# Four column tiles for the scores of one step of an attention kernel

**Profile.** The page is one execution under the profiler, slowest core; times in us unless marked ns, Lnnn a source line. Parts: engine busy times, 40 slices in busy tenths (PEclk is TensorE's granted clock), DMA queues, the critical chain, the costliest instruction groups (busy, mean ns, idle before and its releaser), DMA issues.

```text
span 3192.0 us, 86493 instructions
## 1 busy us (share of the span) xinstructions
PE 3035.6 (95%) x37325; PEld 1229.2 (39%) x37325; DVE 2561.6 (80%) x2466; ACT 2377.4 (74%) x4610; POOL 812.7 (25%) x698
## 2 busy tenths in 40 slices
PE   4799999999999999999999999999999999999984
PEld 3122222223443444444444444444444444444431
DVE  6888889888877888888888888888888888888841
ACT  0078888887777777777877777777777787777783
POOL 1212232223223122222122222212222212223123
PEclk7589999999999999999999999999999999999997
DMA  5422223344443454443545343445444354534211
GB/s 168 113 62 56 77 80 82 93 90 107 106 76 90 93 111 100 106 80 81 114 90 112 94 94 90 89 93 111 102 104 83 87 104 91 113 94 83 58 31 36
DMA packets 166009, 291.11 MB, mean 91 GB/s; under 512 B 36727, under 2 KB 67083, under 8 KB 165478
## 3 DMA queue, kind: packets, MB, share of 16 engines
q1 hardware_dynamic: 165628, 285.59, 40.0%
HBM read 193.17 MB, written 92.31 MB: 89 GB/s over the span
## 4 chain that ended last, share of the span: by engine, by line
PE 85%; DVE 6%; ACT 4%; issue 2%; SPq 1%; DMA 1%; POOL 0%; ACTq 0%; POOLq 0%; DVEq 0%
PE acc L872 27%; PE sc L841 26%; PE ring L852 23%; PE sc L812 5%; DVE mx L1256 4%; ACT probs L963 4%; PE sc L809 2%; PE ring L822 2%; PE ring L832 0%; ACT ctx_t L995 0%; SPq L489 0%; DVE xhat L1233 0%; DMA res_sb<-resid 0%; SPq L599 0%; DMA xt<-rest_t 0%
## 5 line engine op out<-in xcount | busy, mean ns | idle before, releaser
L1256 DVE TENSOR_REDUCE mx<-ring 128x1 f32<-128x1024 f32 x2048 | 2424.9, 1218 | 475.0 <-PE ring L852 465.9
L963 ACT ACTIVATE probs<-sc 128x512 f32<-128x512 f32 x4096 | 2149.3, 603 | 545.0 <-PE sc L841 540.5
L852 PE MATMUL ring<-k_aug,q_aug 96*32 96x512 bf16 (+1 forms) x13696 | 1582.9, 382 | 33.9 <-DVE mx L1256 20.4
L841 PE MATMUL sc<-q_aug,k_aug 99*32 99x512 bf16 (+1 forms) x13696 | 1545.3, 380 | 31.6 <-ACT probs L963 23.0
L872 PE MATMUL acc<-probs,v_sb 128*32 128x512 f32 x8192 | 1075.5, 595 | 3.8 <-ACT ctx_t L995 3.7
L841 PEld LDWEIGHTS sc<-q_aug,k_aug 99*32 99x32 bf16 (+1 forms) x13696 | 429.9, 95 | 892.7 <-ACT probs L963 548.7
L852 PEld LDWEIGHTS ring<-k_aug,q_aug 96*32 96x32 bf16 (+1 forms) x13696 | 427.7, 96 | 581.6 <-DVE mx L1256 301.8
L872 PEld LDWEIGHTS acc<-probs,v_sb 128*32 128x32 f32 x8192 | 244.9, 110 | 220.7 <-issue 73.3
L1038 POOL TENSOR_TENSOR ctx_t<-ctx_t,rden_b 128x2048 f32<-128x2048 f32 x32 | 145.7, 4553 | 675.1 <-DMA rden_b<-rdens 675.1
L430 POOL CAST msp<-mx 128x32 bf16<-128x32 f32 x64 | 13.4, 210 | 1185.0 <-DVE mx L1256 1185.0
L981 ACT ACTIVATE q<-sc,w_a 128x512 f32<-128x512 f32 x110 | 75.6, 687 | 45.2 <-PE sc L812 43.6
(11 more groups left out here) (114 smaller groups left out, 929.1 us busy)
## 6 DMA issues: line engine op xcount, KB each, us to landing
k_aug<-parts_k SPq DMA_DIRECT2D x300, 128.0 KB
q_aug<-parts_q SPq DMA_DIRECT2D x300, 128.0 KB
parts_k<-ksp SPq DMA_DIRECT2D x32, 768.0 KB, 4.5
parts_q<-qsp SPq DMA_DIRECT2D x32, 768.0 KB, 3.6
xv<-xt SPq DMA_DIRECT2D x32, 512.0 KB, 5.5
res_sb<-resid SPq DMA_DIRECT2D x32, 512.0 KB, 6.8
rden_b<-rdens SPq DMA_DIRECT2D x256, 64.0 KB, 2.3
xk<-xt SPq DMA_DIRECT2D x31, 512.0 KB, 3.8
```

What stands on the lines that cost most here:

```text
L841: last = pe.matmul(bank[m, :], k_aug[rows, g % 2, h, 128 * kc + m.start:128 * kc + m.stop], q_aug[rows, g % 2, h, 512 * qh:512 * qh + 512] ...
L852: last = pe.matmul(region[m, half, :], q_aug[rows, par, h, 128 * qb + m.start:128 * qb + m.stop], k_aug[rows, par, h, 512 * half:512 * hal ...
L963: act.activation(probs[:, n % PRING, score_head(g, j), :], bank, ACT.Exp).then_inc(s["exp_done"], 1)
L1256: dve.tensor_reduce(mx[:, u // 32, u % 32 // 4, h:h + 1], region, AX.XY, ALU.max).then_inc(free, 1)
```

**Timings so far.**

| | before |
|---|---|
| median of 3 runs | 3197.09 us (3196.0 to 3197.45) |
| profiled execution: time / span | 3194.48 us / 3192.0 us |
| busy, share of the span | PE 95%, DVE 80%, ACT 74%, POOL 25% |
| chain that ended last, by engine | PE 85%, DVE 6%, ACT 4% |
| mean granted TensorE clock | 0.974 |
| 691 to 793 us (step 6): busy | PE 101.39, DVE 79.55, ACT 76.16 of 102 us |
| 793 to 888 us (most of step 7): busy | PE 94.96, DVE 77.71, ACT 74.56 of 95 us |

**Task.**

```python
x = x + attention(layernorm(x), ...)      # 16 heads of 8 features
x = x + cell(layernorm(x), ...)           # 6 nodes
# in each node, and in the first layer alike:
scores = jnp.einsum('bqhd,bkhd->bhqk', qh, kh) / sqrt(dh)
attn = jax.nn.softmax(scores, axis=-1)
ctx = jnp.einsum('bhqk,bkhd->bqhd', attn, vh)
```

**Modification.**

`column_tiles` gets the step beside as a second argument, and gives one tile of 128 columns only if both are paired. In step 6 each score is issued as four matmuls of 51 rows by 32 columns in place of one of 51 by 128. The special order of that step goes: a score and a half of a maximum take turns there too, as in all other steps.

```diff
@@ score
-                for m in column_tiles(g):
+                for m in column_tiles(g, g + 1):
                     last = pe.matmul(bank[m, :], k_aug[rows, g % 2, h, 128 * kc + m.start:128 * kc + m.stop],
                                      q_aug[rows, g % 2, h, 512 * qh:512 * qh + 512], start=True, stop=True)
@@ max_scores
-                for m in column_tiles(g + 1):
+                for m in column_tiles(g + 1, g + 1):
@@
-            def column_tiles(step):
-
-                if paired(step):
+            def column_tiles(step, beside):
+
+                if paired(step) and paired(beside):
                     return [slice(0, 128)]
                 return [slice(32 * c, 32 * c + 32) for c in range(4)]
@@ body
-                        if paired(g) and not paired(g + 1):
-                            for k in range(2):
-                                score(g, pair, n, 2 * half + k)
-                            for k in range(2):
-                                max_scores(g, pair, 2 * n + half, k)
-                            continue
                         for k in range(2):
                             if has_b(g):
                                 score(g, pair, n, 2 * half + k)
                             if has_max(g):
                                 max_scores(g, pair, 2 * n + half, k)
```

**After the run.** The kernel now needs 0.63% more time.

The kernel takes 3215.74 us (median of 4 runs, 3213.35 to 3217.48) against 3196.91 us for the kernel before (4 runs): the ratio is 1.0063, 95% interval 1.005 to 1.0076. It is slower by 18.8 us. The profiled execution spans 3211.6 us against 3192.0 us.

The account below looks back on a forecast made before the run. TensorE was taken to bound the one touched step; eight changes of rows lengthen each of 32 slots by 0.58 us, 18 us in all, giving 3215 us, between 3202 and 3226, with 0.76 for slower by over 0.2%.

Parts of the forecast that it names:

- TensorE bounds the step: Seventh paired step, about 691 to 793 us: TensorE busy for nearly all of it, VectorE and ScalarE for about three quarters.
- a change of rows alone costs about 0.1 us: V's projection into 51-row scores, width 128 on both sides: scores start 0.11 us after the projection's stream ends.
- each score becomes a pass of its own: In that step's slots, pairing goes: scores alternate with passes of maxima, eight passes and a product, 2.60 us without changes.
- The slot was forecast at 3.44 us: One slot of that step: 2.60 us plus eight row changes at 0.105 us gives 3.44 us, against 2.86 before.
- The sum, 32 slots at 0.58 us or 18 us for the step: Each of the step's 32 slots takes 0.58 us more, 18 us in all, with no slack elsewhere to absorb it.
- The way to the other side: In that step, 32-column tiles pass from 51 to 96 rows without a drain: slot 2.60 us, kernel 3189 us; faster 0.17.

**Why the prediction was right.**

The main cause of the 18.8 us: in step 6, the only one of 32 that the change touches, scores of 51 rows and maxima of 96 take turns. So they change the height of TensorE's tiles (51 rows fit into one half of the array, 96 do not) eight times in a slot where it was four times, and each change costs 0.11 us of an engine that has none to spare. With scores of 96 rows in the same order and the same column tiles (taken from the next step's queries and keys, so that the kernel computes something else), passes (512 columns streamed through the array) start 0.22 us apart in place of 0.33, the slot falls from 3.48 to 2.59 us, and the kernel takes 3193.43 us, where the kernel before took 3194.41 us beside it. Eight changes at 0.11 us are 0.88 us; 3.48 less 2.59 is 0.89. The order of the matmuls changed alone, with scores of 128 columns, took 3215.35 us; the narrow tiles alone, in the order of before, took 3197.43 us.

Against the kernel before, the changes of height are not all of it. A plain slot, with four scores, four halves of maxima and one product with V, grew by 0.62 us (2.86 to 3.48). The four added changes make 0.44 of them; the other 0.18 are put down to a pass of 0.22 us that the first two scores shared before and no longer share. This split is an estimate from the rows: no run lost the pairs and kept four changes.

- That TensorE bounds the step, so that a longer slot comes out whole, held: it is busy for 123.6 of 123.8 us, while ScalarE and VectorE are busy for 84.5 and 81.3.
- That a change of rows alone costs about 0.1 us, read from V's projection (128 columns, 128 rows) running into a score (128 columns, 51 rows), was the step that decided between slower and faster. It held for tiles of 32 columns: 0.33 us from score to maxima and from maxima to score, 0.22 us where both have full height. The Trainium skill, page TensorEngine Tiling (Array Packing), section Tiling Modes, states that a change of the tiling mode, not just of the tile, drains TensorE, and lists modes of 128 and of 64 rows with the same 32 columns as different ones. The trace agrees that such a change costs time, 0.11 us each.
- Whether the 0.11 us is a drain or the loading of weights that can no longer run ahead was not separated. In the changed kernel weights are loaded only as their matmul starts; in steps of one height the load starts 0.21 us ahead.
- That each score becomes a pass of its own held, but in a plain slot only the first two had shared a pass before. With one height throughout, eight unpaired passes fit in a slot of 2.59 us, less than the 2.86 us of before with its one shared pass and four changes.
- The slot was forecast at 3.44 us (eight passes and a product, 2.60 us, and eight changes at 0.105 us) and is 3.48.
- The sum, 32 slots at 0.58 us or 18 us for the step, was too low: the step grew by 22.0 us. The seven slots with a projection or transposes in their midst grew by 0.88 to 0.89 us (4.51 to 5.40 for a projection of queries or keys, product to product), the other 25 by 0.62 to 0.69, most of them by 0.63. The forecast took one difference for all 32. In a plain slot of the kernel before, the second two scores start one after the other, since the later one waits for ScalarE; after a projection they start together, and there is more to lose.
- That the whole time came out within 1 us of the forecast is partly luck. The interval of its growth, 16 to 24 us, holds the 18 us that were forecast and the 22.0 us of the step alike.
- The way to the other side, tiles of 32 columns that pass from 51 to 96 rows without a drain, with 8 us saved, needed the change of rows to cost nothing, and it does not. Its price was too high as well: without the changes of rows the step shrank by 3.8 us only.

That slots with a projection had more to lose is read off two places of step 6 in the kernel before, one behind a projection (699.61, two scores at once, maxima 0.31 us later) and one in a plain slot (702.20, two scores over 0.66 us, maxima 0.58 us later). The last row, from another plain slot, is the load of weights for the later of two such scores and what it waited for:

```profile
697.69 1.98 PE L812 MATMUL sc<-xk,w_a 128*128 128x512 f32 x4
699.61 0.39 PE L841 MATMUL sc<-q_aug,k_aug 51*128 51x512 bf16 x2
699.92 0.61 PE L852 MATMUL ring<-k_aug,q_aug 96*32 96x512 bf16 x8
...
702.20 0.66 PE L841 MATMUL sc<-q_aug,k_aug 51*128 51x512 bf16 x2
702.78 0.62 PE L852 MATMUL ring<-k_aug,q_aug 96*32 96x512 bf16 x8
...
773.09 0.09 PEld L841 LDWEIGHTS sc<-q_aug,k_aug 51*128 51x128 bf16 x1 [0.18 <-ACT probs L963]
```

Between the two profiled executions, 2.4 of the 22 us came back later, at a projection that waits for a transfer. In the kernel before:

```profile
991.59 0.40 PE L852 MATMUL ring<-k_aug,q_aug 96*32 96x512 bf16 x4
994.37 2.42 PE L812 MATMUL sc<-xk,w_a 128*128 128x512 f32 x4 [2.38 <-DMA res_sb<-resid]
...
997.55 0.64 PE L841 MATMUL sc<-q_aug,k_aug 99*32 99x512 bf16 x4
997.98 0.64 PE L852 MATMUL ring<-k_aug,q_aug 96*32 96x512 bf16 x4
...
999.66 0.39 PE L841 MATMUL sc<-q_aug,k_aug 99*32 99x512 bf16 x4
```

In the changed kernel:

```profile
1013.79 0.40 PE L852 MATMUL ring<-k_aug,q_aug 96*32 96x512 bf16 x4
1015.75 1.98 PE L812 MATMUL sc<-xk,w_a 128*128 128x512 f32 x4 [1.57 <-DMA res_sb<-resid]
...
1019.41 0.39 PE L841 MATMUL sc<-q_aug,k_aug 99*32 99x512 bf16 x4
```

From the maxima ahead of the wait to the scores of the next slot it is 8.07 us before (991.59 to 999.66) and 5.62 us after. TensorE idled 2.38 us there and then ran for a while with passes 0.43 us apart; after the change it idled 1.57 us and kept 0.22. These are single executions, and the wait does not simply follow the end of step 6: it left TensorE idle for 0.62 us with the narrow tiles in the order of before, 1.50 us with the order changed alone and 1.87 us with scores of full height, where the step ended at 796.5, 815.8 and 792.5 us. With the order changed alone the step grew by 21.0 us and the kernel by 20.9 us in runs side by side (3215.35 against 3194.41 us), so there nothing came back that the medians could show.

**What to carry to other kernels.**

Count the changes of tile height (and of width, as read below) on TensorE, not only its passes: group matmuls of one height, and let a neighbour of another height follow a group, not each single pass. Alternating two kinds of matmul is free where they share a height (0.22 us a pass here) and costs half a pass at each turn where they don't (0.33 us). To price a new mix of shapes, look for any place in the trace where the same two heights already meet, and subtract the pass from the distance of the starts.

**What the hardware showed that was not expected.**

- Two scores of 51 rows in four column tiles each, eight matmuls at two heights and four columns, share the array as fully as two of 128 columns do: with the change that follows they take 0.34 us against 0.31 to 0.32. Splitting the pairs into narrow tiles cost 1 us over a whole step.
- A change of width costs about as much as one of height; this is read from rows, and no run tried it by itself. With scores of full height, the maxima, 96 rows in four tiles of 32 columns, start 0.22 us after the scores ahead of them, and the projection behind them, one tile of 128 rows and 128 columns, starts 0.33 us after the maxima (rows below). The step from 96 to 128 rows is not what costs: the product with V, 128 rows in tiles of 32 columns and float32 as the projection is, starts 0.22 us after maxima there (774.09 to 774.31). This fits the projection slots of that kernel, 0.11 us longer than before (4.62 against 4.51): they have two passes more (0.44 us) and, counting both kinds, two changes in place of five (0.33 us less).

```profile
700.21 0.40 PE L844 MATMUL sc<-q_aug,k_aug 96*32 96x512 bf16 x4
700.43 0.40 PE L855 MATMUL ring<-k_aug,q_aug 96*32 96x512 bf16 x4
700.76 1.98 PE L812 MATMUL sc<-xk,w_a 128*128 128x512 f32 x4
```

- After the idle 2.38 us, the stretches from 994 to 997 and from 997 to 1000 us have a mean granted clock of 0.80 and 0.63 of full speed, and passes go from 0.22 to 0.43 us, so part of both ran at the lower level of 1.2 GHz and the rest at 2.4 GHz. After idling 1.57 us at the same place the changed kernel kept a granted clock of 1.00.
